# Attention context computed transposed, with 32-column value weights and probabilities scaled before their transposes

**Trace summary.** One profiled execution on the slowest core, in us unless ns is written; L12 is line 12 of the kernel. 1 busy time (PEld: TensorE's weight loads), 2 busy tenths in 40 slices (PEclk: granted clock), 3 DMA queues, 4 the chain that ended last, 5 costly groups with the idle time before them and its releaser, 6 DMA issues.

```text
span 2075.0 us, 32399 instructions
## 1 busy us (share of the span) xinstructions
PE 1890.8 (91%) x9724; PEld 1560.6 (75%) x9725; DVE 1000.1 (48%) x1641; ACT 676.9 (33%) x1437; POOL 326.2 (16%) x410
## 2 busy tenths in 40 slices
PE   8998999998998999999489999499989998999992
PEld 3897787876886888888367777388868777898971
DVE  2233554555455444555244555534355554545665
ACT  1210322233323323343122332344433233334441
POOL 0000000000040222222110110400000061434430
PEclk9999999999999999999779999699999999999995
DMA  7000000001023443535710001000050004545566
GB/s 306 0 0 0 1 0 0 0 1 41 1 92 142 153 152 106 192 147 187 261 48 1 0 0 41 1 1 0 1 208 1 0 1 124 188 145 174 198 210 228
DMA packets 75302, 173.89 MB, mean 84 GB/s; under 512 B 16192, under 2 KB 22496, under 8 KB 69600
## 3 DMA queue, kind: packets, MB, share of 16 engines
q1 hardware_dynamic: 63968, 141.45, 19.1%
q0 software_dynamic: 11264, 31.53, 4.5%
HBM read 150.87 MB, written 22.08 MB: 83 GB/s over the span
## 4 chain that ended last, share of the span: by engine, by line
PE 80%; DVE 10%; DMA 3%; issue 3%; ACT 2%; POOL 1%; DVEq 1%; SPq 1%; ACTq 0%; POOLq 0%
PE PS L577 31%; PE PS L878 16%; PE PS L898 9%; PE PS L840 8%; PE PS L581 5%; PE PS L635 5%; PE PS L690 4%; DVE R L1277 2%; DMA WC<-in_e_gu 1%; DVE SC L1408 1%; PE PS L589 1%; DVE SC L1340 1%; DVE XL L1415 1%; DVE WE L1603 1%; DVE stat L1260 1%
## 5 line engine op out<-in xcount | busy, mean ns | idle before, releaser
L878 PE MATMUL PS<-WE,XE 128*128 128x512 f32 (+1 forms) x1944 | 401.2, 364 | 8.7 <-DVE WE L1603 7.3
L878 PEld LDWEIGHTS PS<-WE,XE 128*128 128x128 f32 x1944 | 343.3, 191 | 51.0 <-issue 9.5
L577 PE MATMUL PS<-XH,GU 128*128 128x512 f32 x864 | 280.9, 394 | 12.8 <-DVE XL L1415 9.6
L581 PE MATMUL PS<-CST,SC 128*128 128x128 f32 (+1 forms) x1213 | 181.9, 287 | 81.9 <-DVE SC L1306 33.8
L581 PEld LDWEIGHTS PS<-CST,SC 128*128 128x128 f32 (+1 forms) x1213 | 150.8, 151 | 114.1 <-issue 52.6
L898 PE MATMUL PS<-WE,XE 128*128 128x512 f32 (+1 forms) x855 | 213.7, 401 | 13.3 <-DVE WE L1603 7.5
L1603 DVE TENSOR_TENSOR WE<-WC,WE 128x704 fp32r<-128x704 f32 (+2 forms) x144 | 191.6, 1371 | 65.7 <-ACT WE L1113 43.3
L840 PE MATMUL PS<-DN,HID 128*128 128x512 f32 x840 | 202.3, 390 | 3.4 <-DVE HID L1587 3.2
L577 PEld LDWEIGHTS PS<-XH,GU 128*128 128x128 f32 x864 | 164.3, 190 | 49.0 <-DVE XL L1415 9.9
L898 PEld LDWEIGHTS PS<-WE,XE 128*128 128x128 f32 (+1 forms) x855 | 157.4, 190 | 46.8 <-DVE WE L1603 8.2
L840 PEld LDWEIGHTS PS<-DN,HID 128*128 128x128 f32 x840 | 157.3, 188 | 37.5 <-DVE HID L1587 5.0
(11 more groups left out here) (201 smaller groups left out, 2269.8 us busy)
## 6 DMA issues: line engine op xcount, KB each, us to landing
WC<-in_e_gu SPq DMA_DIRECT2D x16, 2048.0 KB, 8.7
WC<-in_e_gu SPq DMA_DIRECT2D x32, 704.0 KB, 4.3
WC<-in_e_d SPq DMA_DIRECT2D x16, 1024.0 KB, 7.2
WC<-in_e_d SPq DMA_DIRECT2D x16, 512.0 KB, 4.1
WAB<-ytok SPq DMA_DIRECT2D x8, 1024.0 KB, 12.2
WAB<-in_s_w SPq DMA_DIRECT2D x1, 5632.0 KB, 16.6
WAB<-in_base_gu SPq DMA_DIRECT2D x1, 4096.0 KB, 23.0
xrows<-SC SPq DMA_DIRECT2D x16, 256.0 KB, 2.6
```

Source lines behind the costliest of these rows:

```text
L577: last = nc.tensor.matmul(out, lhsT, rhs, start=n == 0, stop=n == len(pairs) - 1)
L581: return nc.tensor.transpose(out, src, ident if ident_ is None else ident_)
L878: last = nc.tensor.matmul(PS[:, 2 * blk + part, 0:bw], lhsT, rhs, start=k == 0 and m == 0, stop=k == KC - 1 and m == 2)
```

**Starting point.**

| what | value |
|---|---|
| time, median of 3 runs (lowest to highest) | 2073.22 us (2072.37 to 2077.57) |
| span of the profiled execution | 2075.0 us |
| busy over the span: PE, VectorE, ScalarE, GpSimd | 91%, 48%, 33%, 16% |
| busy in 260 to 320 us (first attention): PE, VectorE, ScalarE | 59.31, 32.09, 17.18 of 60 us |
| busy in 1120 to 1180 us (second attention): PE, VectorE, ScalarE | 56.21, 28.85, 19.90 of 60 us |
| mean granted TensorE clock in these two stretches | 1.00 and 0.97 of full speed |

**Computes.**

```python
scores = jnp.einsum('bqhd,bkhd->bhqk', q, k) / sqrt(32)     # second stage: causal mask
attn = softmax(scores, axis=-1)
ctx = jnp.einsum('bhqk,bkhd->bqhd', attn, v).reshape(b, s, 512)
out = ctx @ Wo + bo
```

**Modification.** The probabilities are divided by their sum before they are transposed: a new VectorE step `weights(b, n)` takes the reciprocal of four sums and multiplies four heads' probabilities in SBUF, in place, by it. Transposes wait for this step (`pn`) and no longer for the exponentials. The product with the values now takes 32 columns of the values as the weights and 128 transposed probabilities as the moving side, at the column position of its head, so the context arrives in PSUM transposed. VectorE's `context` and TensorE's `context_flip` go, and ScalarE copies the context straight from bank 6. The projection of the first query tile moves from unit 5 to unit 4.

```diff
 def flips(b, n):
     t = n // NG
-    pe.wait_ge(s["e"], HEAD + 2 * NG * b + n + 1)
+    pe.wait_ge(s["pn"], HEAD + 2 * NG * b + n + 1)
...
 def mixes(b, n):
     t, g = n // NG, n % NG
     if g == 0:
-        pe.wait_ge(s["cn"], HEAD + 2 * b + t)
+        pe.wait_ge(s["cte"], HEAD + 2 * b + t)
     for f in range(2):
         pe.wait_ge(s["pt"], HEAD + 4 * NG * b + 2 * n + f + 1)
-        for hh in range(2):
-            c = HD * (HPG * g + 2 * f + hh)
-            last = product(PS[:, 6, c:c + HD], [(PT[:, f, hh, j, :], V[:, j, c:c + HD])
-                                                for j in range(keys(causal_, t))])
+        for j in range(keys(causal_, t)):
+            for hh in range(2):
+                h = 2 * f + hh
+                c = HD * (HPG * g + h)
+                last = nc.tensor.matmul(PS[HD * h:HD * h + HD, 6, P * g:P * g + P], V[:, j, c:c + HD], PT[:, f, hh, j, :],
+                                        start=j == 0, stop=j == keys(causal_, t) - 1, tile_position=(0, HD * h))
...
-def context_flip(b, t, nxt):
-    pe.wait_ge(s["cn"], HEAD + 2 * b + t + 1)
+def project(b, t, nxt):
+    pe.wait_ge(s["cte"], HEAD + 2 * b + t + 1)
...
-    for k in range(KC):
-        last = flip(PS[:, 7, P * k:P * k + P], ctxn[:, P * k:P * k + P])
-    last.then_inc(s["ct"], 1)
-
-def project(b, t):
-    pe.wait_ge(s["cte"], HEAD + 2 * b + t + 1)
     product(PS[:, 7, :], [(ctxT[:, k, :], A["o"](k)) for k in range(KC)]).then_inc(s["y"], 1)
...
             if n == NG:
-                context_flip(b, 0, nxt)
-            if n == NG + 1:
-                project(b, 0)
+                project(b, 0, nxt)
...
 def context_out(b, t):                                     # ScalarE
-    act.wait_ge(s["ct"], HEAD + 2 * b + t + 1)
-    nc.scalar.activation(ctxT.rearrange("p k n -> p (k n)"), PS[:, 7, :], ACT.Copy).then_inc(s["cte"], 1)
+    act.wait_ge(s["ctx"], HEAD + 2 * b + t + 1)
+    act.wait_ge(s["y"], HEAD + 2 * b + t)
+    nc.scalar.activation(ctxT.rearrange("p k n -> p (k n)"), PS[:, 6, :], ACT.Copy).then_inc(s["cte"], 1)
...
-def context(b, t):                                         # VectorE
-
-    c = slice(4 * NG * t, 4 * NG * t + 4 * NG)
-    own(v.reciprocal(rinv[:, c], sums[:, c]))
-    dve.wait_ge(s["ctx"], HEAD + 2 * b + t + 1)
-    dve.wait_ge(s["ct"], HEAD + 2 * b + t)
-    v.tensor_tensor(ctxn.rearrange("p (h d) -> p h d", h=HEADS), PS[:, 6, :].rearrange("p (h d) -> p h d", h=HEADS),
-                    rinv[:, c].unsqueeze(2).to_broadcast([P, HEADS, HD]), ALU.mult).then_inc(s["cn"], 1)
+def weights(b, n):
+
+    c, w = HPG * n, P * keys(causal_, n // NG)
+    dve.wait_ge(s["e"], HEAD + 2 * NG * b + n + 1)
+    own(v.reciprocal(rinv[:, c:c + HPG], sums[:, c:c + HPG]))
+    for h in range(HPG):
+        ins = v.tensor_scalar(PR[:, n % 2, h, 0:w], PR[:, n % 2, h, 0:w], rinv[:, c + h:c + h + 1], None, ALU.mult)
+    ins.then_inc(s["pn"], 1)
...
     for n in range(2 * NG):                                # VectorE, units
         flipped(b, n)
         if n + 2 < 2 * NG:
             tops(b, n + 2)
-        if n == NG - 1:
-            context(b, 0)
+        if n + 1 < 2 * NG:
+            weights(b, n + 1)
...
     tops(b + 1, 0)
     tops(b + 1, 1)
+    weights(b + 1, 0)
     residual(img, b, 1)
```

More of the change, by code:

```diff
@@ L187, in build @@
         PT = SC[:, 2048:3072].rearrange("p (s h j n) -> p s h j n", s=2, h=2, j=2)
-        ctxn = SC[:, 3072:3584]
         ctxT = chunks(SC[:, 3584:4096])
@@ L265, in sems @@
             return {n: sem(f"{prefix}_{n}") for n in names.split()}
-        att = sems("att", "var rstd xn tp xnt qk qe ke v ve s nm e t pt ctx cn ct cte y d res")
+        att = sems("att", "var rstd xn tp xnt qk qe ke v ve s nm e pn t pt ctx cte y d res")
         lnp = sems("ln", "var rstd xn tp xnt low cols st")
@@ L765, in attention @@
                     maps(b + 1, A["q"], 0)
-                    context_flip(b, 1, True)
                     maps(b + 1, A["k"], 2)
@@ L770, in attention @@
                     scores(b + 1, 1)
-                    project(b, 1)
+                    project(b, 1, True)
                 b = b0 + B - 1
                 units(b, False)
-                context_flip(b, 1, False)
-                project(b, 1)
+                project(b, 1, False)
             def norms(l):
@@ L1000, in exps @@
                     act.wait_ge(s["t"], HEAD + 4 * NG * b + max(0, 2 * n - 2))
-                    if n % NG == 0:
-                        act.wait_ge(s["cn"], HEAD + 2 * b)
                     for h in range(HPG):
@@ L1017, in units @@
                             columns(b + 1, n - 3)
-                        if n == NG + 2:
+                        if n == NG + 1:
                             context_out(b, 0)
@@ L1374, in units @@
                             norm(img + 1, b + 1, n - 1)
-                    context(b, 1)
                 b0 = B * AT[l]
@@ L1387, in attention @@
                 tops(b0, 1)
+                weights(b0, 0)
                 with dve.Fori(0, B - 1) as img:
                     b = img + b0
-                    own.enter(img, 2 + 2 * NG + 2 + (2 * K2 if l == 3 else 0))
+                    own.enter(img, 2 + 2 * NG + 2 * NG + (2 * K2 if l == 3 else 0))
                     units(img, b, True)
```

**Predicted.** TensorE was taken to bound the kernel before, and a ring through VectorE's scaling the changed one. Eight images at 8.8 us more each make 70, less 3 for shorter tails: 2141 us, range 2108 to 2185.

**Effect.** Run time went up by 2.8%.

The changed kernel takes 2132.29 us (2127.22 to 2144.13) where the kernel before takes 2075.39 us beside it: 56.9 us more, ratio 1.0275, 95% interval 1.0245 to 1.0305. The forecast was 2141 us in a range of 2108 to 2185.

What follows compares the result with a forecast made beforehand.

Steps and rivals of the forecast that it cites:

- A ring of transposes, scores, maxima and scaling sets the unit: In attention units: the next transposes wait for scaling, which stands behind maxima two units ahead; a unit grows by 1.8 us.
- The unit's length: Time from one unit's transposes to the next in attention: about 6.1 us with the scaling, against 4.34 before.
- The hand-over to TensorE: Between the end of VectorE's scaling and TensorE's next transposes: 0.2 us per unit.
- The faster product matters little: Value products, 1.87 us per unit, fall inside TensorE's wait for the scaling, so their speed with 32-column weights matters little.
- the unit that holds the projection: In each image this unit stays bound by TensorE and gains nothing.
- The last two units: In each image, these and the start, where scaling follows the first exponentials, together add about 1.2 us.
- A lower clock: TensorE's clock may fall in the new gaps and add to the slowdown; no size given.
- The sum: Over eight images, 8.8 us each make 70 us more; shorter tails of the two attention stages give back 3.
- The way to the other side: Scaling fits VectorE's slack and 32-column products overlap, saving about 0.9 us per unit: about 2010 us; chance of faster 0.05.

**Why the forecast of a slower kernel held, and where its terms were off.**

The main cause of the 56.9 us by which the kernel got slower is the scaling step in VectorE's order, for which TensorE's transposes wait. With the scaling alone added to the kernel before, and the old value product kept, the kernel took 2159.99 us against 2075.67, 84.3 us more. With the same instructions on VectorE but no transposes waiting for them it took 2105.56 us. So 54.4 us of the 84.3 come with the wait of TensorE's transposes, and 29.9 with VectorE's added work, which delays the copies of the transposes; both contain time at a lower TensorE clock. The new product and the missing context transposes, added to the scaling, give 27.7 us back (2159.99 to 2132.29).

- **A ring of transposes, scores, maxima and scaling sets the unit: right.** The prediction said that transposes would come behind maxima that belong to a unit two further on. In the trace after, the multiplications end at 384.82 us and the transposes begin at 384.88; a unit takes 5.88 us in place of 4.34. With the new product but the scaling taken out, some units take 3.3 us.
- **The unit's length: 6.1 us foreseen, 5.88 measured while the clock is high.** In the unit read here, the scaling was sized well (reciprocal and gap 0.34, multiplications 1.14, together 1.48 us against an estimate of 1.55). The hand-over to TensorE was taken as 0.2 us and was 0.06, and the reciprocal started at 383.34, before the end of the maxima's last step at 383.40. This term was about 0.2 us per unit too high.
- **The faster product matters little: only half right.** Of an image's eight units, five have the long wait, and in these it is free: run three times over there, it cost nothing. In the other three it counts. In that same run, whose clock stayed high, the unit that holds the projection took 6.88 us (390.54 to 397.42). Before, it took 8.30 with four more transposes, about 7.9 without them, so it is about 1.0 us shorter where the forecast saw no gain. The last two units took 6.01 us (403.19 to 409.20) where they took 6.42, while the forecast added 1.2 us for them and the start of an image. That step was mis-sized. The 27.7 us above, 3.5 us per image over eight images, are not the product's price alone, as both kernels run partly at the lower clock.
- **A lower clock was named and given no price.** After waits of 1.7 to 2.5 us, transposes took up to 1.97 us instead of 1.09 and a unit 7.43 us; the granted clock over an image was 0.93. When the product was run three times, the wait shrank by 0.9 us, the granted clock was 1.00, and the kernel took 2112.96 us, about 18 us less by the ratios. So about a third of the 56.9 us goes through the clock. The Trainium skill, "TensorE: Matmul & The Clock Gate", section "What's actually happening", says that the clock gate follows how busy the engine has lately been; the trace agrees, as work that is of no use to the result brought the clock back. How long the waits are does not settle it: with the scaling alone and the old product no wait in an image was longer than 1.4 us, and its granted clock was 0.95. What does settle it stays open.
- **The sum.** 67 us more were foreseen (70 less 3) and 56.9 came. With the product run three times and the clock high, an image took 70.0 us in place of 65.3: 4.7 more, where the forecast added up 8.8. The difference is in the terms above: by this image five units grow by 1.5 us each and not 1.8, about 12 us over eight images, and the projection's unit and the last two make about 21. The clock, about 18 us, was left out of the sum and hid more than half of that. So the direction and the cause were right, but that the total came nearer than its terms is luck.
- **The way to the other side**, a scaling that fits into VectorE's slack, did not come about: VectorE was busy for only half of the span, and yet TensorE waited for the scaling for 11.2 us of one image. A gain from the new product is real when the scaling is gone: an image then takes 60.4 us against 65.3 before.

The split between wait and added work was measured with the old product in place. With the new product it was not tried, and there TensorE leaves VectorE's copies less time. Nor was the other order tried, the scaling ahead of the maxima. In the changed kernel's unit of 384.88 us the exponentials were done at 385.45, well ahead of the maxima at 389.34, and before the maxima of this unit and the one ahead of it VectorE stood idle for 1.77 and 0.88 us, where the scaling takes 1.48; what that order would cost is not shown.

**What to carry to other kernels.**

Before adding a step to an engine with slack, write down what stands ahead of it in that engine's order, and who waits for it: here a step of 1.5 us behind the maxima of a later unit closed a ring, and the engine's busy share (48% before) did not show it. Work saved inside a wait was worth nothing and even cost: with the product run three times over there, an image's granted clock rose from 0.93 to 1.00 and the kernel took about 18 us less. Look at the granted clock by stage before and after. A change with two parts is best taken apart: here one part alone cost 84.3 us, and the other was a gain.

**What the runs showed of the hardware.**

The value products with 32-column weights overlap in fp32. Sixteen passes of 128 columns take 0.66 us and 48 take 1.54, so each further pass adds (1.54 - 0.66) / 32 = 0.0275 us, while the transposes, also 128 columns a pass, start 0.115 us apart (eight in 0.92). The Trainium skill, "TensorE: Matmul & The Clock Gate", section "The mechanism" of its part on packing small matmuls, describes how products at different tile positions run concurrently; the trace agrees, with a factor of about four between 0.115 and 0.0275 us for the four column positions of a unit. No run had all products at one position, so how much of the factor comes from the positions is not shown.

TensorE's clock fell where waits of only 1.7 to 2.5 us came back in every unit with a scaling (granted clock 0.93 over an image), and also where they were 0.8 to 1.4 us with the old product (0.95). It stayed at its upper level through an image where the waits were 0.8 to 1.6 us and the new product was run three times over (1.00). So the length of a wait does not tell whether the clock falls.
